# Bias matmuls in full 128x128 shape, and the last Sinkhorn block as two interleaved chains

**Profile.** How to read it: one execution, slowest core, us unless ns; L and a number is a source line. 1 busy time by engine, 2 the same in 40 slices (tenths; PEclk the granted TensorE clock), 3 DMA queues, 4 the chain that set the end, 5 groups by cost and what they waited for, 6 DMA issues and landing times.

```text
span 2329.3 us, 48891 instructions; the slowest of 8 cores (2307.6 to 2329.3 us)
## 1 busy us (share of the span) xinstructions
PE 2142.5 (92%) x17991; PEld 1307.3 (56%) x18272; DVE 1559.5 (67%) x3057; ACT 1154.1 (50%) x1568; POOL 139.0 (6%) x241
## 2 busy tenths in 40 slices
PE   4789899999999999999899999999899999999775
PEld 3778655666777677777554444445444444444332
DVE  5888544567777677777410028898588856887287
ACT  4889633455666566666432232356424652343340
POOL 0000111111111111100000000000000000000100
PEclk8999999999999999999999999999999999999887
DMA  9999698899999999999867777698867968678566
GB/s 262 311 298 302 133 131 117 120 124 119 119 123 119 120 118 120 121 112 111 202 191 217 219 224 248 186 303 268 266 212 232 299 221 272 217 235 263 202 245 266
DMA packets 177831, 463.75 MB, mean 199 GB/s; under 512 B 11616, under 2 KB 11776, under 8 KB 165376
## 3 DMA queue, kind: packets, MB, share of 16 engines
q0 software_dynamic: 58336, 164.85, 44.6%
q1 hardware_dynamic: 119264, 295.77, 40.6%
HBM read 491.19 MB, written 144.71 MB: 273 GB/s over the span
## 4 chain that ended last, share of the span: by engine, by line
PE 69%; DVE 14%; DMA 7%; issue 5%; ACT 4%; SPq 0%; DVEq 0%; ACTq 0%; POOLq 0%
PE psm L897 31%; PE psq L795 17%; PE pss L820 7%; PE pv L836 7%; DVE bn L1384 4%; DVE probs L1435 2%; DMA xt<-xk 2%; PE psy L1015 2%; PE psD L999 1%; DMA wsl<-wo_bf_d 1%; PE psF L921 1%; DMA wkv_bf<-wkv 1%; DMA wsl<-wbt_bf_d 1%; ACT q_bf L1128 1%; DVE Tb L1586 1%
## 5 line engine op out<-in xcount | busy, mean ns | idle before, releaser
L897 PE MATMUL psm<-wsl,actT 128*128 128x512 bf16 x3984 | 913.8, 381 | 16.0 <-DMA wsl<-wo_bf_d 5.0
L1435 DVE TENSOR_TENSOR probs<-pss,mask 128x1024 f32<-128x1024 f32 (+6 forms) x585 | 534.2, 939 | 188.1 <-PE pss L820 163.8
L897 PEld LDWEIGHTS psm<-wsl,actT 128*128 128x128 bf16 x4096 | 389.9, 98 | 458.9 <-issue 28.7
L1150 ACT ACTIVATE probsT<-probs 128x1024 bf16<-128x1024 f32 (+1 forms) x436 | 454.7, 1047 | 366.9 <-DVE probs L1435 358.9
L795 PE MATMUL psq<-lnT_own,wq_bf 128*128 128x512 bf16 x1883 | 474.1, 381 | 13.4 <-DMA wq_bf<-wq 3.1
L836 PEld LDWEIGHTS pv<-vt,probsT 128*128 128x128 bf16 x3446 | 228.8, 98 | 110.3 <-issue 25.8
L836 PE MATMUL pv<-vt,probsT 128*128 128x129 bf16 x3446 | 269.8, 221 | 19.2 <-ACT probsT L1150 8.2
L1448 DVE TENSOR_TENSOR xs<-psm,xs 128x512 f32<-128x512 f32 x128 | 87.5, 687 | 296.8 <-PE psm L897 196.5
L1166 ACT ACTIVATE xb<-xs,nm 128x512 bf16<-128x512 f32 x128 | 92.1, 720 | 377.5 <-DVE xs L1448 377.3
L820 PE MATMUL pss<-q_bf,kfm 128*128 128x128 bf16 x3446 | 264.8, 219 | 13.1 <-ACT q_bf L1128 7.8
L795 PEld LDWEIGHTS psq<-lnT_own,wq_bf 128*128 128x128 bf16 x2048 | 184.8, 98 | 158.0 <-issue 8.8
(11 more groups left out here) (167 smaller groups left out, 1654.6 us busy)
## 6 DMA issues: line engine op xcount, KB each, us to landing
wsl<-wo_bf_d SPq DMA_DIRECT2D x64, 1024.0 KB, 7.8
wsl<-wbt_bf_d SPq DMA_DIRECT2D x64, 1024.0 KB, 8.8
xt<-xk SPq DMA_DIRECT2D x48, 1024.0 KB, 8.1
wq_bf<-wq POOLq DMA_DIRECT2D x128, 256.0 KB, 9.0
wo_bf_d<-wo POOLq DMA_DIRECT2D x32, 1024.0 KB, 12.3
wbt_bf_d<-wbt POOLq DMA_DIRECT2D x32, 1024.0 KB, 15.7
x_d<-xs SPq DMA_DIRECT2D x128, 256.0 KB, 9.3
xbuf<-x_d POOLq DMA_DIRECT2D x12, 2048.0 KB, 13.1
```

The costliest lines, as they stand in the source:

```text
L897: ins = pe.matmul(psm[t][:], actT[st % 2][:, f, 128 * t:128 * (t + 1)], wsl[k % 4][:, ff, :], start=(f == 0), stop=(f == NF - 1 and st < 2))
L1150: act.activation(probsT[:, n % 3, 0:w], probs[:, n % 2, 0:w], AF.Exp, scale=SLOPES[h]).then_inc(s_ex, 1)
L1435: ins = v.tensor_tensor(probs[:, n % 2, 128 * pos:128 * (pos + cnt)], pss[n % 2][:, 128 * pos:128 * (pos + cnt)], mask[:, 128 * b:128 * (b ...
```

**Timings so far.**

| what | before |
|---|---|
| median of three runs | 2333.66 us |
| the profiled execution, its own time | 2330.92 us |
| its span, slowest core (all: 2307.6 to 2329.3) | 2329.3 us |
| PE busy | 2142.5 us (92%) |
| DVE busy | 1559.5 us (67%) |
| chain that ended last, PE / DVE | 69% / 14% |
| bias matmuls, all | 64, from 1657.1 to 2194.6 us, 385 ns each |
| last Sinkhorn, VectorE | 2208.34 to 2288.75 us |
| mixing on TensorE (psD from wmix) | 64 matmuls, 29.8 us, from 2295.17 us |

**Reference program.**

```python
x = x + attn_a(layernorm(x), Wqkv, Wo)      # causal, ALiBi, 32 query heads, one K/V head
x = x + ffn(layernorm(x), ...)
x = x + layernorm(x) @ weight.T + bias      # attn_b
x = x + ffn(layernorm(x), ...)
# ffn, for every token, n = 4 streams of 1024:
#   H_res = sinkhorn(x_norm @ W_res.T + base) 50 iterations, 4x4, rows and columns in turn
#   H_pre, H_post = softmax(...)
#   y = (x . H_pre) @ W_branch
#   out = ((1-g) I + g H_res) @ x_streams + y * H_post
```

**Modification.** The bias row's buffer and the stationary operand get all 128 partitions. `brow` is zero but for partition 0, into which the bias is loaded as before; `row0` is ones in partition 0 and zero elsewhere, and takes the place of `zrow`. A matmul that cleared psL with `zrow` now uses partition 32 of `row0`. GpSimd writes the constants at the start. In the last block the six operations of an iteration are issued twice each, for tiles 0-1 and 2-3, in turn; each waits for the operation two before it.

```diff
-    brow = at("brow", [1, 2, 512], BF16, 2304)
+    brow = at("brow", [128, 2, 512], BF16, 2304)
-    zrow = at("zrow", [1, 128], BF16, 5824)
+    row0 = at("row0", [128, 128], BF16, 5824)
...
                 if c == 16:
                     sp.wait_ge(d_pcs, 16)
+                    sp.wait_ge(s_r0, 2)
...
-        g.memset(zrow[:], 0.0)
+        g.memset(row0[:], 0.0).then_inc(s_r0, 1)
+        g.wait_ge(s_r0, 1)
+        g.memset(row0[0:1, :], 1.0)
...
+        g.wait_ge(s_g, 1)
+        g.memset(brow[:], 0.0).then_inc(s_r0, 1)
         g.wait_ge(d_x2[0], 16)
...
-                ins = pe.matmul(psm[t][:], onesb[0:1, :], brow[0:1, c % 2, :],
+                ins = pe.matmul(psm[t][:], row0[:], brow[:, c % 2, :],
                                 start=False, stop=True)
...
-                pe.matmul(psL[:].rearrange("p a n -> p (a n)"), zrow[:], onesb[0:1, 0:96],
+                pe.matmul(psL[:].rearrange("p a n -> p (a n)"), row0[32:33, :],
+                          onesb[32:33, 0:96],
                           start=True, stop=False)
...
+        def half(tile, g):
+            return tile[:, 2 * g:2 * g + 2]
+
+        def two_chains(it):
+            for g in range(2):
+                if it == 0:
+                    continue
+                v.tensor_tensor(half(Tb, g), half(Kp, g), rows(half(vb, g)), ALU.mult
+                                )._wait_ge(s_dv, n_dv[0] - 1).then_inc(s_dv, 1)
+                n_dv[0] += 1
+            for g in range(2):
+                v.reduce_sum(half(Sm, g), half(Kp if it == 0 else Tb, g), AX.X
+                             )._wait_ge(s_dv, n_dv[0] - 1).then_inc(s_dv, 1)
+                n_dv[0] += 1
+            for g in range(2):
+                v.reciprocal(half(ub, g), half(Sm, g))._wait_ge(
+                    s_dv, n_dv[0] - 1).then_inc(s_dv, 1)
+                n_dv[0] += 1
...
                 if q == 3 and it == 2:
                     select_pre()
+                if q == 3:
+                    two_chains(it)
+                    continue
```

More of the change, by code:

```diff
@@ L425, in build_program @@
     d_br = [sem(f"d_br{k}") for k in range(2)]
+    s_r0 = sem("s_r0")
     d_xb = [sem(f"d_xb{k}") for k in range(3)]
@@ L555, in load_xs @@
                     sp.wait_ge(d_pcs, 16)
+                    sp.wait_ge(s_r0, 2)
                 if c >= 18:
                     sp.wait_ge(s_mm, 4 * (c - 2) + 4)
-                sp.dma_start(brow[:, c % 2, :], bias_bf_d[:, 512 * cb:512 * (cb + 1)]
+                sp.dma_start(brow[0:1, c % 2, :], bias_bf_d[:, 512 * cb:512 * (cb + 1)]
                              ).then_inc(d_br[c % 2], 16)
@@ L1454, in cols, with rows @@
             return t44.rearrange("p a (i o) -> p a i o", o=1).broadcast_to([128, 4, 4, 4])
-        def rows(t44):
-            return t44.rearrange("p a (o i) -> p a o i", o=1).broadcast_to([128, 4, 4, 4])
+        def rows(t4):
+            return t4.rearrange("p a (o i) -> p a o i", o=1).broadcast_to(
+                [128, t4.shape[1], 4, 4])
+        def half(tile, g):
[15 more added lines that the diff above has]
+                n_dv[0] += 1
+            for g in range(2):
+                v.tensor_tensor(half(Tb, g), half(Kp, g).rearrange("p a i j -> p a j i"),
+                                rows(half(ub, g)), ALU.mult
+                                )._wait_ge(s_dv, n_dv[0] - 1).then_inc(s_dv, 1)
+                n_dv[0] += 1
+            for g in range(2):
+                v.reduce_sum(half(Sm, g), half(Tb, g), AX.X)._wait_ge(
+                    s_dv, n_dv[0] - 1).then_inc(s_dv, 1)
+                n_dv[0] += 1
+            for g in range(2):
+                v.reciprocal(half(vb, g), half(Sm, g))._wait_ge(
+                    s_dv, n_dv[0] - 1).then_inc(s_dv, 1)
+                n_dv[0] += 1
         def col4(t4, n):
```

**Outcome.** The edit saved 0.73% of the run time.

| what | before | after |
|---|---|---|
| median | 2338.69 us (5 runs, these two kernels together) | 2318.35 us (5 runs, 2314.24 to 2320.93) |
| ratio | | 0.9927, 95% interval 0.9913 to 0.9941 |
| profiled execution, its own time | 2330.92 us | 2318.95 us |
| its span, slowest core | 2329.3 us | 2317.3 us |
| its span, mean of eight cores | 2321.9 us | 2309.0 us |

The kernel became 0.73% faster: 17 us (14 to 20 by the interval). Between the two profiled executions it is 12 to 13 us, as the one of before was a quick one. One of the five executions of before was disturbed (2559.68 us) and lifts its median; the ratio rests on the undisturbed executions of both kernels.

The account below looks back on a forecast made before the run. TensorE was taken to bound the two biased projection stages, then VectorE alone the last block's 49 Sinkhorn iterations. 2333.7 - 11.5 (bias) - 12 (Sinkhorn) + 1 (end) = 2311 us, range 2302 to 2324.

Parts of the forecast that it names:

- The Sinkhorn term: Last block's Sinkhorn on VectorE: two interleaved chains take 1.40 us an iteration instead of 1.64, 12 us over 49 iterations.
- The strongest rival: Last Sinkhorn: waits on the own semaphore prevent overlap; 2.7 us an iteration, 51 us more, about 2372 us; chance of slower 0.07.
- The cost of a bias: Biased projection stages on TensorE: full shape gives back 0.21 us per bias, 13 us over 64, of which 11.5 counted.
- hardly a gap: Two biased projection stages, up to about 2195 us: TensorE works through the psm matmuls almost without pause and bounds them.
- The charge for the end: Result's stores at the end: issued behind the last z transfer, which doesn't move with the Sinkhorn; 1 us lost.

Follow-up runs that it names:

- the bias part alone: Full-shape bias matmuls with the last Sinkhorn as one chain of four tiles, against the kernel before; ratio 0.9968 (0.9953 to 0.9983).
- the two chains alone: The last Sinkhorn as two chains, with the bias matmul again one row by one row, against the kernel before; ratio 0.9986 (0.9959 to 1.0014).
- four kernels with full-shape biases: Whole change, full-shape biases with one Sinkhorn chain, whole without last z store, whole with four y stores ahead; ratios to before 0.9927, 0.9968, 0.9898, 0.9933.
- the other three kernels: Full-shape biases with one Sinkhorn chain, whole change without last z store, whole change with four y stores ahead; ratios to before 0.9968, 0.9898, 0.9933.

**Why the prediction was right, and two of its terms were not.**

I had predicted 2311 us, 2302 to 2324, from 2333.7: 11.5 us from the bias matmuls, 12 us from the Sinkhorn, and 1 us lost at the end. Measured were 2318.35 us and 0.73% (14 to 20 us) less than before. The direction and the range held, and the two gains come about as I had said; what reaches the end was less than forecast in two terms, by 4.6 us each. The main cause of the gain is the two together: the last Sinkhorn brings the mixing 11.9 us forward, of which the end gives back 5.6, and the cheaper bias matmuls shorten the projections by 6.9 us. Each was also seen alone: the bias part alone made the kernel 0.32% faster (0.17% to 0.47%). With the two chains alone the timed ratio (0.9986, 0.9959 to 1.0014) doesn't prove a gain of the slowest core, but the mean span of the eight cores was 4.8 us shorter (2.4 to 7.2) over eight executions against eighteen of before.

**The Sinkhorn term was right.** I had said that a half-size operation takes 0.19 to 0.20 us, that an independent one can start 0.11 us behind, and that an iteration would so take 1.40 us instead of 1.64. It takes 1.39. The strongest rival, that operations waiting on VectorE's own semaphore would not overlap and an iteration take 2.7 us, did not happen: each operation waits for the one two places back, which has ended by then, and pairs of 0.30 us follow each other every 0.23 us.

**The cost of a bias was right, what reaches the end was not.** Each of the 64 bias matmuls now takes 0.21 us less, as forecast, 13 us in all. I let 11.5 of it through, as if TensorE alone bounded these stages; from the first to the last bias matmul the kernel became only 6.9 us shorter (6.9 to 8.8 in four kernels with full-shape biases). TensorE's waits in it rose from 12.1 to 16.2 us a core. Here those of core 5, before and then after, from the first to the last bias matmul (engine, line, what it waited for, us in total, times, longest):

```profile
PE psL L938 <- ACT xbT L1180: 3.7, 1, 3.7
PE psF L921 <- ACT xb L1166: 2.1, 2, 1.7
PE psF L947 <- ACT xbT L1180: 1.7, 1, 1.7
PE psm L897 <- DMA wsl<-wbt_bf_d: 1.5, 2, 1.3
PE psF L1026 <- ACT actT L1268: 1.2, 1, 1.2
PE psm L902 <- DMA brow<-bias_bf_d: 0.9, 2, 0.7
PE psF L947 <- ACT xp_bf L1203: 0.8, 1, 0.8
```

```profile
PE psm L903 <- DMA wsl<-wbt_bf_d: 4.3, 3, 2.2
PE psL L945 <- ACT xbT L1187: 3.5, 1, 3.5
PE psF L954 <- ACT xp_bf L1210: 2.6, 3, 0.9
PE psF L954 <- ACT xbT L1187: 2.3, 1, 2.3
PE psF L1033 <- ACT actT L1275: 1.2, 1, 1.2
PE psm L908 <- DMA brow<-bias_bf_d: 1.1, 2, 0.7
PE psF L927 <- ACT xb L1173: 0.4, 1, 0.4
```

The wait for xp_bf is VectorE's: it makes xp in its fixed order behind a Sinkhorn block, ScalarE casts it, TensorE transposes it. Before, TensorE waited for it once; after, three times, and on every core (mean 0.80 us before, 2.65 after). With every second iteration left out of the two Sinkhorns that run in these stages the wait went back to 0.86 us and the stretch lost another 2.4 to 4.3 us. And with the bias matmuls left out altogether, a further 13.8 us of TensorE's work, the stretch lost only 8.4 to 9.5. So a microsecond less of TensorE's work in these stages is worth five to seven tenths of one. The wait for xp_bf makes up 1.9 of the 4.1 us by which the waits rose; the rest is waits for xb (1.0 to 2.2 us, but 0.8 to 1.7 in the other three kernels), for xbT (4.7 to 5.3) and for the weights by DMA (2.8 to 3.4), and no run varied what causes those. I had read "hardly a gap" as "TensorE alone bounds it" and taken 1.5 us off; the term should have been read against VectorE, which is busy for 40 to 46 of every 50 us in seven of ten such stretches (core 5 before). Of the 6.3 us that are missing between 13.2 and 6.9, the waits account for 4.1 and a lower granted clock for about 1 in this pair of executions (below); the last 1 us I can't place.

**The charge for the end was five times too small, and its reason held only in part.** I had charged 1 us because the stores to y are issued behind the last z transfer, which doesn't move with the Sinkhorn. From the last mixing matmul to the end it now takes 10.6 us instead of 5.0. With the last z store left out, and so the last load of zr 12 us ahead of the first store to y, it took 5.0 us again and the ratio fell from 0.9927 to 0.9898. But with the first four stores to y issued ahead of SyncE's wait for the last z store it still took 9.8 us: the order that I had charged for is worth about 0.8 us. It is the traffic: from the first store on, 8.4 MB of y and 2 MB of zr are left, and core 0 moved them at a mean of 347 GB/s in 30 us, while TensorE and VectorE were done with the mixing after 22. The load took 10 us, in which no store landed, and the 16 stores behind it 1.2 to 1.4 us each.

Part of it could have been read from the trace of before: there the last load took 7.7 to 9.7 us, and at the 420 to 450 GB/s that the z transfers reached in their best moments a store takes 1.2 us, so that load and stores make about 28 us (an estimate), against the 25 that would have left core 0's end unchanged. The rest, the slower pace of load and stores together, no trace of before shows. I counted only when the stores start, not what they have to queue behind.

**What to carry to other kernels.**

Give a matmul that stands between full-shape ones the full shape too, padded with zeros, and check its neighbour: half of the gain here was in the matmul behind it. A chain of small dependent VectorE operations that is bound by their fixed time is shortened by cutting it into two independent chains, with each wait set two operations back. When a serial phase is shortened, add up what DMA has still to move behind it, each transfer at the time that it takes in a trace, and not at the pace of the phase that fed the stores: work that hid under the old phase becomes the new end.

**What the runs showed of the hardware.**

The granted clock dips inside the busy projection stages. Core 5 after, four stretches of 2 us (busy times of TensorE, weight loads, VectorE, ScalarE, GpSimd, then granted clock, DMA share, GB/s):

```profile
1936.30:1938.30 2.00, 0.23 (x2) 0.14 (x3) 1.84 (x7) 0.00 (x0) 0.00 (x0) 1.00 1.05 380
1938.30:1940.30 2.00, 2.00 (x8) 0.83 (x7) 1.75 (x8) 1.52 (x4) 0.00 (x0) 0.68 1.04 291
1940.30:1942.30 2.00, 2.00 (x13) 1.19 (x11) 1.74 (x8) 0.53 (x1) 0.00 (x0) 0.50 1.01 373
1942.30:1944.30 2.00, 2.00 (x11) 0.92 (x10) 1.76 (x8) 0.49 (x1) 0.00 (x0) 0.97 1.06 407
```

TensorE was nearly idle for 2 us, waiting for weights by DMA, and then worked at 0.50, the 1.2 GHz level, for more than 3 us. Added up over the stretch of the biases (one minus the granted clock, times the length of each 10 us slice), the clock cost 2.1 us a core before and 3.2 after. It scatters (2.1 to 3.2 in four kernels with full-shape biases), so that the rise is not shown to come from the change. A wait can so cost more than its own length.

The rate at which a core's stores drain took two values. From 9 us after its first store on, core 0 of the whole change moved 400 to 433 GB/s; core 6 of the kernel with the chains alone moved 352 GB/s over 12 us, with the DMA engines as busy:

```profile
2300.00:2312.00 12.00, 11.33 (x27) 4.75 (x25) 8.96 (x8) 0.00 (x0) 0.00 (x0) 1.00 1.02 352
```

The Trainium skill, HBM Reference, "Specifications (TRN2)", gives about 425 GB/s for a core that streams alone and about 358 when both cores of its pair stream. The two values here lie near these levels; no trace shows which cores streamed at the same time, so that this is the reason stays open.
